# Graph layer pair on one core: skip rows made between the layers, and one edge tile in 20 picked by TensorE

## The diff under test

1. The skip half leaves the first block. The second product of a tile has 257 columns (`KW`): the 256 of k and one more, the skip weights times the gate vector (`turn_gate`), which gives `zs` at once. The transposed normalised tile is kept in `xs`, in place of `hT`; the skip weights stay in `wskT`.
2. In the block between, TensorE makes all 25 skip tiles at its start, 256 columns and a bias row each, in six banks. ScalarE copies each to `xs` ahead of the exponential of its group. Square roots stand earlier in ScalarE's order, and evictions of `y` later; those of the last three groups are VectorE's. TensorE multiplies group 3 behind the transposes of group 4.
3. In the last block every 20th edge tile from 39 on is picked (19 tiles). ScalarE builds the one-hots, as relu(1 - (id - src)^2). The sources are loaded into two buffers, 60 edge tiles ahead.

```diff
-                    for n, (lo, hi) in enumerate(((0, 2 * D), (2 * D, 4 * D))):
+                    for n, (lo, hi) in enumerate(((0, 2 * D), (2 * D, 2 * D + KW))):
...
+                def turn_gate():
+                    dve.wait_ge(gate_in, 16)
+                    f(V.tensor_tensor(gate_u[:, :], gate[:, 0:D], gate[:, 2 * D:3 * D], ALU.add))
+                    dve.wait_ge(weights_copied, 6)
+                    for c in range(2):
+                        last = V.scalar_tensor_tensor(dot[:, c, :], wskT[:, c, :], 1.0, gate_u[:, :], ALU.mult, ALU.mult,
+                                                      accum_out=wT[:, c, 3 * D:3 * D + 1])
...
                     V.tensor_tensor(kx[:, T, :], bank[3 + 2 * b][:, 0:D], bias[:, 2 * D:3 * D], ALU.add)
-                    V.tensor_tensor(xs[:, T, :], bank[3 + 2 * b][:, D:2 * D], bias[:, 3 * D:4 * D], ALU.add).then_inc(proj_read, 1)
-                    if T >= 1:
-                        dot_skip(T - 1)
+                    V.tensor_scalar(zs[:, T:T + 1], bank[3 + 2 * b][:, D:D + 1], skip_off[:, 0:1], None, ALU.add).then_inc(proj_read, 1)
...
-        BY_DVE = FIRST[LAST - 1]
+        BY_DVE = FIRST[LAST - 2]
...
                 def mix(g):
                     lo, hi = GROUPS[g]
                     for T in range(lo, hi):
+                        dve.wait_ge(skip_kept, T + 1)
...
             @block.tensor
             def _(pe):
+                for T in range(NT):
+                    if T >= 6:
+                        pe.wait_ge(skip_kept, T - 5)
+                    for c in range(2):
+                        T_.matmul(bank[T % 6][:, 0:D], xs[:, T, c * P:(c + 1) * P], wskT[:, c, :], start=(c == 0), stop=False)
+                    T_.matmul(bank[T % 6][:, 0:D], ones[0:1, :], bsk[0:1, :], start=False, stop=True).then_inc(skip_done, 1)
...
+                for g in range(LAST + 1):
+                    turn_rows(g)
+                    if g == LAST:
+                        multiply_rows(LAST - 1)
+                    if g != LAST - 1:
+                        multiply_rows(g)
...
-        EVERY = 25
+        EVERY = 20
+        FETCHED = 60
...
+                def build_src(k, q):
+                    n = k * PIECES + q
+                    act.wait_ge(src_read, k + 1)
+                    if n >= 2:
+                        act.wait_ge(src_hot_used, n - 1)
+                    for j in range(NB):
+                        last = A.activation(src_hot[:, n % 2, j, :], src_f[:, :], ACT.Square, bias=node_id[:, q * NB + j:q * NB + j + 1], scale=-1.0)
+                    apart.follow(last)
+                    A.activation(src_hot[:, n % 2, :, :], src_hot[:, n % 2, :, :], ACT.Relu, bias=ones[:, 0:1], scale=-1.0).then_inc(src_hot_ready, 1)
...
+                    if r + 3 in piece_at:
+                        build_src(*piece_at[r + 3])
```

More of the change, by code:

```diff
@@ L80, in gnn_kernel @@
         kx = sb("kx", [P, NT, D])
-        gate_u = sb("gate_u", [P, D])
+        wskT = sb("wskT", [P, 2, D])
+        bsk = sb("bsk", [1, D])
         gate_w = sb("gate_w", [P, D])
@@ L173, in gnn_kernel @@
         h_buf = tb("h_buf", [P, 2, D])
-        hT = tb("hT", [P, 2, 2, P])
         qv_out = tb("qv_out", [P, 2, 2 * D])
-        dot = tb("dot1", [P, 2, D])
+        dot = tb("dot1", [P, 3, D])
+        gate_u = tb("gate_u", [P, D])
         def moments(f, lo=0, hi=NT):
@@ L238, in _ @@
                 load_w(3, Wskip, ks_weights_in)
+                sp.dma_start(gate[:, :], Wgate[0, :].partition_broadcast(P)).then_inc(gate_in, 16)
                 for n, vec in enumerate((bq, bv, bk, bskip)):
@@ L458, in read_edges @@
                     V.tensor_tensor(e_start[:, :, 0], e_dst[:, :, 0], prev_f[:, :], ALU.not_equal)
-                    dve.wait_ge(gate_in, 16)
-                    V.tensor_tensor(gate_w[:, :], gate[:, D:2 * D], gate[:, 2 * D:3 * D], ALU.subtract)
-                    f(V.tensor_tensor(gate_u[:, :], gate[:, 0:D], gate[:, 2 * D:3 * D], ALU.add))
+                    f(V.tensor_tensor(gate_w[:, :], gate[:, D:2 * D], gate[:, 2 * D:3 * D], ALU.subtract))
                 def staircase():
@@ L519, in read_rows @@
                     V.tensor_scalar(row_any[:, :], bank[6][0:1, 0:STEPS], 1.0, NEG, ALU.min, ALU.mult).then_inc(pick_read, 1)
[L521 to L528, removed]
+                def turn_gate():
[5 more added lines that the diff above has]
+                                                      accum_out=wT[:, c, 3 * D:3 * D + 1])
+                    last.then_inc(gate_turned, 1)
+                    dve.wait_ge(bias_in, 64)
+                    f(V.scalar_tensor_tensor(dot[:, 2, :], bias[:, 3 * D:4 * D], 1.0, gate_u[:, :], ALU.mult, ALU.mult, accum_out=skip_off[:, 0:1]))
+                turn_gate()
                 def body(T, i, b, last):
@@ L1198, in _ @@
                     norm_rows(g)
+                    if g == 0:
+                        for k in range(2):
+                            act.wait_ge(w1_turned, k + 1)
+                            A.copy(w1T[:, 2 * k:2 * k + 2, :], bank[6 + k][:, :].rearrange("p (k d) -> p k d", k=2)).then_inc(w1_copied, 1)
+                    if g >= 3:
+                        keeps(g - 3, 1)
                     if g >= 2:
@@ L1223, in _, with turn_rows @@
                 pe.wait_ge(w1_copied, 2)
-                for g in range(LAST + 1):
+                pe.wait_ge(skip_kept, NT)
+                def turn_rows(g):
                     for j, (lo, hi) in enumerate(TWOS[g]):
```

100 lines of the change are left out of this document (52 added, 48 removed).

## What the kernel has to compute

```
h = maximum(layernorm(x), 0)                                  # first layer
q, k, v, skip = h @ Wq.T + bq, h @ Wk.T + bk, h @ Wv.T + bv, h @ Wskip.T + bskip
e  = sum over a head of q[src] * k[dst] / 8;  sa = softmax of e over the edges of a node   # 4 heads of 64
rst = segment_sum(sa * v[src], dst)
g  = sigmoid(concat[skip, rst, skip - rst] @ Wgate.T + bgate)
rst = g * skip + (1 - g) * rst
x  = x + prelu(layernorm(rst) * ln_w + ln_b)
h  = maximum(layernorm(x), 0)                                 # second layer
agg = segment_sum(h[src] * edge_weight, dst) / degree
x  = x + concat[agg, h] @ W.T + b
```

## The kernel as it stood

| | us |
|---|---|
| median of 3 runs | 1363.66 |
| lowest and highest | 1361.84 and 1365.1 |
| the profiled execution | 1366.28 |
| its span | 1364.5 |
| TensorE busy, and share of the span | 1139.8, 84% |
| VectorE busy | 1111.5, 81% |
| GpSimd busy | 818.0, 60% |
| ScalarE busy | 605.4, 44% |

### Profiler output for the unedited kernel

One profiled execution on the slowest core, in us unless ns is written; L12 is line 12 of the kernel. 1 busy time (PEld: TensorE's weight loads), 2 busy tenths in 40 slices (PEclk: granted clock), 3 DMA queues, 4 the chain that ended last, 5 costly groups with the idle time before them and its releaser, 6 DMA issues. The chain is left out here.

```text
span 1364.5 us, 21536 instructions
## 1 busy us (share of the span) xinstructions
PE 1139.8 (84%) x4928; PEld 836.3 (61%) x4928; DVE 1111.5 (81%) x2953; ACT 605.4 (44%) x2275; POOL 818.0 (60%) x875
## 2 busy tenths in 40 slices
PE   6989689999999999999984056798988988888887
PEld 3434467777777777777762045576766766676664
DVE  5545579999999999999998983687888878777877
ACT  2112269988989989989993573000000000000000
POOL 3000677777777777777740001777777777777774
PEclk9999889999999999999997577899999999999988
DMA  7111577777777777777771012333333333333335
GB/s 194 39 47 73 168 204 208 206 208 207 210 204 209 207 208 208 205 207 209 208 219 39 0 46 72 106 107 107 108 108 107 109 106 107 109 106 108 109 105 156
DMA packets 76828, 193.15 MB, mean 142 GB/s; under 512 B 15682, under 2 KB 31970, under 8 KB 76708
## 3 DMA queue, kind: packets, MB, share of 16 engines
q0 software_dynamic: 54960, 168.60, 43.4%
q1 hardware_dynamic: 18238, 19.97, 4.7%
q10 hardware_dynamic: 3510, 3.20, 0.7%
HBM read 178.68 MB, written 13.03 MB: 141 GB/s over the span
## 5 line engine op out<-in xcount | busy, mean ns | idle before, releaser
L641 POOL DMA_INDIRECT ring<-qv_tab,v_src x440 | 425.1, 966 | 260.8 <-POOLq L210 125.1
L1297 POOL DMA_INDIRECT y_ring<-y_tab,e_idx x401 | 382.1, 953 | 264.0 <-POOLq L1038 142.2
L702 ACT ACTIVATE ring<-ring 128x64 f32<-128x64 f32 x1720 | 430.0, 334 | 0.0
L1438 DVE SCALAR_TENSOR_TENSOR kx<-bank,rdeg,kx 128x256 f32 x440 | 212.3, 483 | 106.4 <-PE bank L1394 98.7
L750 PE MATMUL bank<-kx,hotT 128*128 x880 | 238.9, 396 | 43.3 <-ACT hotT L659 43.3
L1394 PE MATMUL bank<-y_ring,hot 128*128 x880 | 234.2, 403 | 32.8 <-SPq L1318 17.4
L764 PE MATMUL bank<-ring,hot 128*128 128x261 f32 x880 | 256.7, 390 | 2.7 <-DVE acc L939 2.4
L750 PEld LDWEIGHTS bank<-kx,hotT 128*128 128x128 f32 x880 | 162.7, 193 | 98.6 <-issue 78.4
L1373 PE MATMUL bank<-acc,src_hot 128*128 128x256 f32 x750 | 184.6, 394 | 37.4 <-DVE src_hot L1418 37.4
L1394 PEld LDWEIGHTS bank<-y_ring,hot 128*128 128x128 f32 x880 | 165.4, 198 | 81.5 <-issue 61.2
L939 DVE TENSOR_TENSOR acc<-acc,bank 128x261 f32 x440 | 183.6, 417 | 10.9 <-PE bank L764 6.1
(11 more groups left out here) (228 smaller groups left out, 928.4 us busy)
## 6 DMA issues: line engine op xcount, KB each, us to landing
ring<-qv_tab,v_src POOLq DMA_INDIRECT x440, 3.7
y_ring<-y_tab,e_idx POOLq DMA_INDIRECT x401, 2.8
qv_tab<-qv_out SPq DMA_DIRECT2D x25, 256.0 KB, 2.0
y_tab<-acc SPq DMA_DIRECT2D x12, 256.0 KB, 2.1
out_dram<-kx ACTq DMA_DIRECT2D x24, 128.0 KB
xs<-in_x_dram SPq DMA_DIRECT2D x4, 640.0 KB, 12.4
kx<-in_x_dram SPq DMA_DIRECT2D x4, 640.0 KB
src_i<-in_src_dram SPq DMA_DIRECT2D x15, 64.0 KB, 3.0
```

What stands on the lines that cost most here:

```text
L641: pool.indirect_dma_start(one_step(r, 0, 2 * D), None, qv_tab, bass.IndirectOffsetOnAxis(ap=v_src[:, r:r + 1], axis=0)).then_inc(got[r % R ...
L702: A.activation(part, part, ACT.Copy, scale=one_step(r, EX + h, EX + h + 1)).then_inc(scaled, 1)
L1297: pool.indirect_dma_start(y_ring[:, e % RH, :], None, y_tab, bass.IndirectOffsetOnAxis(ap=e_idx[:, e:e + 1], axis=0)).then_inc(y_got[e % R ...
L1438: V.scalar_tensor_tensor(row, bank[r % SB][:, 0:D], rdeg[:, bass.ds(tiles[r % U], 1)], row, ALU.mult, ALU.add).then_inc(sums_added, 1)
```

## Expected

Bounds: TensorE (with VectorE's table steps early) in the first block, VectorE in the block between, the TensorE-VectorE loop in the last. Span 1364.5 - 19.9 + 13 - 6 = 1351.6 us, 1350.8 against the median; range 1338 to 1372.

## Timing with the edit

New time over old: 0.9887, so faster.

Against 1362.75 us of the kernel before (median of 4, 1361.29 to 1365.1) the changed kernel took 1346.25, 1348.08 and 1348.41 us: ratio 0.9887, 95% interval 0.9865 to 0.9909, so 1.1% faster; 1350.8 was forecast. Over all 16 the mean is 1366.2 us, so on average the change gains nothing. Rival (b) of the prediction is about just this, and e7 and e8 take it up.

What follows compares the result with a forecast made beforehand.

Steps and rivals of the forecast that it cites:

- Rival (b): Block between: skip products run at TensorE's low clock, 32 us added, 1383 us; chance 0.06.
- tiles 10 to 24, first block: TensorE is the limit there; narrower products save 0.86 us a tile, 12.9 us in all.
- ahead of tile 10: First block, earlier tiles: TensorE's smaller products and VectorE's dropped operations together save 7.8 us.
- first mix in the block between: VectorE's first mix waits for an exponential queued behind ScalarE's evictions of skip tiles: 15.8 us later.
- block between: Skip products delay the first normalisation by 17 us, earlier square roots give back 4.3: 13 us longer.
- pick cycle: Last block: without VectorE's one-hots the TensorE-VectorE loop opens, a pick every 3.88 us in place of 4.54.
- hand-over stall a period: Last block: TensorE waits 1.6 us per 20 steps while ScalarE copies the last pick and builds new one-hots.
- us a step while picks run: Last block: TensorE's pace falls from 1.187 to 1.175 us a step over 366 steps, saving 4.4 us.
- last block: 6 us shorter: 4.4 from TensorE's pace, 1.5 from earlier picks; ends -11 and +12.
- Rival (a): Last block: hand-over and ScalarE's waits make picks cost 1.23 us a step, whole kernel 1371 us; chance 0.16.
- Rival (c): Block between grows only 8 us and the last block reaches the gathers, -11: 1340.8 us; chance 0.15.
- (d): First block: table steps, not tiles, set the pace, so only 12 us are won: 1358.7 us; chance 0.08.

Runs made afterwards that it cites:

- e7: Changed kernel without the bias row of the skip products, four matmul instructions a tile in place of six: ratio 0.972, 1327.18 to 1328.59 us.
- e8: Changed kernel with the skip products' bias as a full 128-row product, zero-padded: ratio 0.9792, 1334.21 to 1340.19 us.
- e3: Kernel before with the changed last block alone: ratio 0.9928, 1354.78 to 1355.28 us.
- e5: e3 with every 25th edge tile picked, as in the kernel before, in place of every 20th: ratio 0.9922, 1354.47 to 1357.03 us.
- e6: e3 with the first one-hot of the next picked tile ahead of the copy of the last one on ScalarE: ratio 0.9891, 1350.37 to 1353.85 us.
- e10: Kernel before with only the bias row of the last block's own tiles made a full 128-row product: ratio 0.9963.
- e4: Changed kernel with ScalarE's exponentials ahead of most copies of skip rows in the block between: ratio 0.9743, 1326.77 to 1332.85 us and one 1354.78.
- e11: Changed kernel again, no edit, more executions: four at 1346.06 to 1350.15 us, two at 1382.45 and 1383.84; ratio 0.989.
- e1: Changed kernel again, no edit: three executions at the low clock, 1384.86 to 1385.29 us, the other 1349.89.
- e2: Changed kernel with the last block of the kernel before: one execution at full clock, 1360.12 us, three at 1390.29 to 1394.89.
- e9: Changed kernel with the edits of e4, e6 and e8 together: ratio 0.9723, 1324.02 to 1326.37 us.
- e12: e9 with e10's edit too: ratio 0.9741.

## Review

### Why the prediction came out

| step | forecast | measured |
|---|---|---|
| tiles 10 to 24, first block | -12.9 | -12.1 |
| ahead of tile 10 | -7.8 | -10.0 |
| end of the first block | +0.8 | +0.5 |
| first mix in the block between | +15.8 | +17.7 |
| first normalisation there | +17 | +18.7 |
| block between | +13 | +13.2 |
| pick cycle | 3.88 | 3.89 |
| hand-over stall a period | 1.6 | 1.22 (1.03 of it idle) |
| us a step while picks run | 1.175 | 1.160 |
| last block | -6 | -10.9 |
| whole span | -12.9 | -19.3 |

The time is right within 0.2%, and most steps are. The sum is short by 6 us on the two profiled executions. They differ more than the medians: before's took 1366.28, 3.5 above the median of 1362.75, and the gain by the ratio is 15.4. So a part of the closeness is luck: the short sum was taken off a median that lay well below the profiled execution.

- **First block.** The mechanism held (the transposes of tiles 10 and 23, at 84.18 and 132.47 us, are now at 74.19 and 112.03). Per tile 0.80 in place of 0.86 was saved, since every fifth tile now waits longer for `h_buf`, a cover that I hadn't named. Ahead of tile 10 I was 2.2 us short. A part of that is spread: the first gather of the same code is at 139.78 to 142.43 in the five profiles with the old first block (before, e3, e5, e6, e10; mean 141.6) and at 120.52 to 121.93 in the nine with the new one (mean 121.2), which makes 20.4 against the 19.9 forecast.
- **Block between.** The step held: VectorE waits where I said, on the instruction that I said (18.5 us in all, where I had some 14). The term of the skip product was low, 1.58 against 1.685, since I took it from `multiply_own`: there the four instructions stand behind full ones and take 0.96 us, here behind a one-row product and take 1.06. 23 x 0.105 = 2.4 us is more than the miss at the first mix (1.9). The give-back was 5.5 in place of 4.3. The root waits of before (1.47, 2.81 and a third of 7.17 us for the last group, which I hadn't named) became 2.04 and 0.36 behind the first normalisation, 9.0 less, and waits for products (+1.7) and VectorE's own evictions (+2.1) took some of it back; that the net came near my count is in part luck. e4 shows by experiment that the order on ScalarE was the cause.
- **Last block.** This is the step that was mis-sized, "I take 1.175". Measured between the third pick (step 21, 867.73) and the last (step 389, 1294.67) it is 426.9 / 368 = 1.160, and 368 x 0.015 = 5.5 us is about the whole miss (4.9). A period of 20 steps takes 23.2 us on average, not 23.7 as my sum had it. The hand-over is the term that was too large: from the pick at 901.47 to the one at 906.58 it is 5.11 us, 1.22 above the 3.89 of a run, where I had 1.6. One period, 906.58 to 929.30, takes 22.7 us, which is 5 x 3.88 + 1.2 + 2.1; by the average some 0.5 of the 0.6 us of other waits is there too. I stated -11 as the end of the range with "just above the gathers" and should have seen how close the sum of the period came to it. "GpSimd's 5 us are not seen" was right in its net, for a reason that only e5 and e6 show: they were won and given to the hand-over.
- **Rival (a)** (a build of 3.4 us, 1.23 a step) did not happen: five Squares and a Relu are 1.57 + 0.83 = 2.4 us, for which I had 2.5. **Rival (c)** is half of what came: the last block's -11, but with a middle of +13. **(d)** fell with the 10 us ahead of tile 10.
- **Rival (b)** was my gravest misjudgement, though the comparison doesn't show it. Mechanism and place were as written, and I gave it 0.06; it came in half of the executions. The time met (1383 forecast, 1382 to 1386 measured) is in part luck: the added 32 us measured 36 (8 executions at 1384.3 on average, 8 at 1348.0), and the forecast under it was 2.8 too high. The rows that should have raised the chance were the earlier trace rows: the clock was falling at that very barrier. I took it that dense work would soon lift the clock. The trace disagrees for this work: TensorE is busy without a gap from 716 to 790 us at 0.50. The Trainium skill ("TensorE: Matmul & The Clock Gate", Part 1) has the rule that activity releases the throttle, and warns in the same part that the gate has been seen stuck for over 50 us, at a quarter of the clock, where this case shows half; I used the first and didn't weigh the second.

### What to carry to other kernels

When work is moved under another engine's shadow, look at what else stands in order behind its evictions: the small instruction that the critical engine waits for (here an exponential of 0.2 us) belongs ahead of copies that come at a producer's pace. Change who does a job and how much of it apart: here the new builder gave all, the four picks more nothing until the hand-over was mended. And don't feed a bias through a one-row product where a zero-padded full one has room.

### What the hardware showed

- **One-row products.** At full clock the pair of instructions takes 0.62 us from start to start, the 128-row pair 0.43, and its four full neighbours 1.06 against 0.86 (e11 and e8). A one-row product among full ones costs 0.39 us more than a full one in its place. The Trainium skill ("TensorEngine Tiling (Array Packing)", Key Properties) says that a change of tiling mode drains the engine; a drain ahead of and behind the one-row pair would fit these rows, but no run here shows that the one-row form is such a change.
- **A low clock that stays.** In three profiles the granted clock falls some 1.7 us after TensorE has resumed from 1.4 us of idle at the barrier, and by their times and mean clocks 12 of 24 executions with one-row skip products are of that kind. With one-row products among them it didn't come back while they ran, in any of three profiles (the first of the changed kernel, e1, e2). Stretches of the first:

```profile
716.00:790.00 74.00, 74.00 (x142) 38.97 (x140) 22.56 (x90) 16.16 (x45) 0.00 (x0) 0.50 0.01 2
826.00:832.00 6.00, 6.00 (x28) 5.15 (x26) 5.90 (x15) 2.09 (x6) 0.00 (x0) 0.91 0.13 44
```

TensorE is busy in every microsecond of both; the first holds skip products at 0.50, the second transposes and products of `y`, full ones only, at 0.91. Kernels with full products alone in the skip rows, after the same 1.4 us, had no such execution in 20, ten of them on a chip where the one-row form was never run. So one-row products are a likely condition of it, and not a shown one. What they do to the clock stays open too, since none of the profiles of e7, e8, e9 and e12 has a fall there: whether without them the clock doesn't fall or comes back at once can't be read.
- **The kernel before** is at 0.50 over the same part of its block between (736 to 790 us) with hardly any work on TensorE, so that it cost nothing there.
